# Row maxima written straight into the first group's query operand, and each block of weighted values issued in two parts

**Profile.** One profiled execution on the slowest core, in us unless ns is written; L12 is line 12 of the kernel. 1 busy time (PEld: TensorE's weight loads), 2 busy tenths in 40 slices (PEclk: granted clock), 3 DMA queues, 4 the chain that ended last, 5 costly groups with the idle time before them and its releaser, 6 DMA issues. The chain is left out here.

```text
span 523.2 us, 12524 instructions
## 1 busy us (share of the span) xinstructions
PE 478.3 (91%) x3679; PEld 371.1 (71%) x3679; DVE 375.2 (72%) x919; ACT 298.0 (57%) x738; POOL 350.0 (67%) x581
## 2 busy tenths in 40 slices
PE   3589999999999999989999699588999999999994
PEld 2336777776677677766777466346999999999663
DVE  5388688878878878877888878426766568767446
ACT  2115668767767776876787458432555555555310
POOL 5695887778587867857766504777777277157671
PEclk9659999999999999999999889969999999999998
DMA  5431154313222312524321100113444355344532
GB/s 153 113 89 46 37 165 138 87 51 92 54 59 77 90 36 60 184 75 133 88 61 39 30 0 24 43 45 102 124 135 130 110 145 146 96 142 123 151 91 76
DMA packets 55144, 47.62 MB, mean 91 GB/s; under 512 B 7600, under 2 KB 49712, under 8 KB 55088
## 3 DMA queue, kind: packets, MB, share of 16 engines
q1 hardware_dynamic: 50992, 38.53, 26.5%
q0 software_dynamic: 4096, 8.40, 5.4%
HBM read 16.35 MB, written 17.43 MB: 65 GB/s over the span
## 5 line engine op out<-in xcount | busy, mean ns | idle before, releaser
L834 DVE TENSOR_REDUCE MX<-ps 128x2 f32<-128x512 f32 x256 | 169.6, 687 | 51.3 <-PE ps L1117 48.4
L544 ACT ACTIVATE PR<-ps 128x512 f32<-128x512 f32 x256 | 146.8, 597 | 71.1 <-PE ps L1134 69.8
L1117 PE MATMUL ps<-KZ,QK 96*128 96x512 f32 x256 | 119.9, 475 | 12.6 <-DVE MX L834 7.5
L1134 PE MATMUL ps<-QK,KZ 104*128 104x256 f32 x512 | 114.6, 308 | 4.1 <-DMA QK<-MT 2.5
L1134 PEld LDWEIGHTS ps<-QK,KZ 104*128 104x128 f32 x512 | 89.9, 191 | 36.7 <-issue 17.3
L1380 PE MATMUL ps<-tok,VX 128*128 128x128 f32 x680 | 90.1, 276 | 2.1 <-DVE VX L1027 1.9
L408 POOL DMA_INDIRECT PR<-ys,SLOT x64 | 63.0, 984 | 42.6 <-DMA ys<-late 22.5
L439 POOL TENSOR_SCALAR KZ<-QK,cst 128x256 fp32r<-128x256 f32 x192 | 88.6, 477 | 0.0
L1380 PEld LDWEIGHTS ps<-tok,VX 128*128 128x128 f32 x680 | 82.6, 192 | 2.9 <-DVE VX L1027 2.8
L391 POOL DMA_INDIRECT xs<-XN,SLOT x64 | 62.8, 981 | 19.6 <-issue 19.6
L1117 PEld LDWEIGHTS ps<-KZ,QK 96*128 96x128 f32 x256 | 51.0, 200 | 30.2 <-DVE MX L834 13.4
(11 more groups left out here) (125 smaller groups left out, 632.0 us busy)
## 6 DMA issues: line engine op xcount, KB each, us to landing
QK<-HL SPq DMA_DIRECT2D x192, 64.0 KB, 2.0
HL<-xs SPq DMA_DIRECT2D x27, 192.0 KB
ys<-late SPq DMA_DIRECT2D x27, 192.0 KB
xs<-XF SPq DMA_DIRECT2D x8, 512.0 KB, 3.7
up_raw<-in_w_up SPq DMA_DIRECT2D x9, 256.0 KB, 2.8
out<-X SPq DMA_DIRECT2D x8, 256.0 KB, 2.7
xs<-XF SPq DMA_DIRECT2D x3, 448.0 KB, 3.4
dn_raw<-in_w_down SPq DMA_DIRECT2D x9, 128.0 KB, 2.6
```

The costliest lines, as they stand in the source:

```text
L544: act.activation(PR[:, h % 8, :, :], ps[:, SB + (pb + h) % 3, :].rearrange("p (a t) -> p a t", a=TT), ACT.Exp, scale=SCALE).then_inc(ex_ok, 1)
L834: dve.tensor_reduce(MX[:, qt, 2 * hp:2 * hp + 2], ps[:, SA + u % 2, :].rearrange("p (h k) -> p h k", h=2), op=ALU.max, axis=AX.X).then_inc ...
L1117: mm(ps[:, SA + u % 2, :], QK[0:KA, pa, 0, g, qt * P:(qt + 1) * P], KZ[0:KA, pa, g, j:j + 2, :], start=True, stop=True).then_inc(sa_ok, 1)
L1134: last = mm(ps[:, SB + (pb + h) % 3, kt * S:(kt + 1) * S], KZ[0:KB, pb, g, j, kt * P:(kt + 1) * P], QK[0:KB, pb, 0, g, :], start=True, sto ...
```

**Starting point.**

| | before |
|---|---|
| median of 3 runs | 524.31 us (522.38 to 524.96) |
| profiled execution, its time | 525.02 us |
| its span in the trace | 523.2 us |
| mean granted TensorE clock | 0.957 of full speed |
| TensorE busy | 478.3 us, 91% |
| VectorE busy | 375.2 us, 72% |
| ScalarE busy | 298.0 us, 57% |
| GpSimd busy | 350.0 us, 67% |

**Computes.**

```python
q = rope(xn @ Wq + bq); k = rope(xn @ Wk + bk); v = xn @ Wv + bv   # 16 heads of 8
scores = einsum('bhqd,bhkd->bhqk', q, k) / sqrt(8)
attn = softmax(scores, axis=-1)
x = x + einsum('bhqk,bhkd->bhqd', attn, v) @ Wo + bo
gates = sigmoid(xn2 @ Wg); vals, idx = top_k(gates, 2); vals /= vals.sum()
x = x + (shared(xn2) + sum_e w[t, e] * (silu(xn2 @ We1[e]) * (xn2 @ We3[e])) @ We2[e]) / 3
```

**Patch.** The maxima are moved onto output partitions 96 to 127 by plain matmuls with the identity, and ScalarE copies them into rows 96 to 127 of the first group's query operand itself. One broadcast transfer copies these 32 rows to the other three groups. The masks, now one set per group, select a group's own rows in the padded keys, and a head's matmul takes all 128 rows. The first four heads wait for ScalarE's copy only, the others for the transfer. Each block of weighted values is issued in two parts, by halves of the keys, with a head and a unit between them (after the last one only a head).

```diff
-                    for g in range(G):
-                        sp.dma_start(QK[KA:KB, ph, 0, g, :].bitcast(F32), MT[8 * g:8 * g + 8, :].bitcast(F32)).then_inc(sh_ok[g], 16)
+                    sp.dma_start(QK[KA:P, ph, 0, 1:G, :].bitcast(F32),
+                                 QK[KA:P, ph, 0, 0:1, :].bitcast(F32).broadcast_to([P - KA, G - 1, S])).then_inc(sh_ok, 16)
...
                 def maxima_evac():
                     act.wait_ge(mt_ok, i + 1)
-                    if not isinstance(i, int) or i >= 1:
-                        for g in range(G):
-                            act.wait_ge(sh_ok[g], 16 * i)
-                    act.activation(MT[:, :], ps[0:32, PM, 0:S], ACT.Copy).then_inc(mts_ok, 1)
+                    act.activation(QK[KA:P, ph, 0, 0, :], ps[KA:P, PM, 0:S], ACT.Copy).then_inc(mts_ok, 1)
...
-            def heads_out(b, pb, g):
+            def heads_out(b, pb, g, kt):
...
-                for kt in range(TT):
-                    for j in range(J):
-                        last = mm(ps[32 * j:32 * j + 32, PU, (g % 2) * S:(g % 2 + 1) * S],
-                                  VX[:, pb, kt, G * g + j, :], PR[:, (G * g + j) % 8, kt, :],
-                                  start=kt == 0, stop=kt == TT - 1)
-                last.then_inc(pv_ok, 1)
+                for j in range(J):
+                    last = mm(ps[32 * j:32 * j + 32, PU, (g % 2) * S:(g % 2 + 1) * S],
+                              VX[:, pb, kt, G * g + j, :], PR[:, (G * g + j) % 8, kt, :],
+                              start=kt == 0, stop=kt == TT - 1)
+                if kt == TT - 1:
+                    last.then_inc(pv_ok, 1)
...
-                    if h % J == 0:
-                        pe.wait_ge(sh_ok[h // J], (b + 1) * 16)
+                    if h == 0:
+                        pe.wait_ge(mts_ok, b + 1)
+                    elif h == J:
+                        pe.wait_ge(sh_ok, (b + 1) * 16)
...
-                                  KZ[0:KB, pb, g, j, kt * P:(kt + 1) * P], QK[0:KB, pb, 0, g, :],
+                                  KZ[:, pb, g, j, kt * P:(kt + 1) * P], QK[:, pb, 0, g, :],
...
-                        last = pe.transpose(ps[0:32, PM, a * P:(a + 1) * P],
-                                            MHL[:, a, :, :, :].rearrange("p g l j -> p (g l j)").bitcast(F32), ident)
+                        last = mm(ps[KA:P, PM, a * P:(a + 1) * P],
+                                  MHL[:, a, :, :, :].rearrange("p g l j -> p (g l j)").bitcast(F32), ident,
+                                  start=True, stop=True)
...
-                unit(1); head(1); maxima_rows(); heads(2)
-                unit(2); head(2); unit(3)
+                unit(1); head(1); maxima_rows(); heads(2, 0)
+                unit(2); head(2); heads(2, 1); unit(3)
...
-                unit(7); heads(3); head(7)
-                unit(8); head(8)
+                unit(7); heads(3, 0); head(7)
+                unit(8); heads(3, 1); head(8)
...
-                unit(11); heads(0); head(11)
+                unit(11); heads(0, 0); head(11)
...
-                unit(12); attention_T(); head(12)
+                unit(12); heads(0, 1); attention_T(); head(12)
...
-                unit(15); heads(1); head(15); gate_logits()
+                unit(15); heads(1, 0); head(15); heads(1, 1); gate_logits()
```

More of the change, by code:

```diff
@@ L44 @@
 KA = 96
-KB = 104
 NBUF = 3
@@ L53 @@
 C_MASK = C_IDENT + P
-C_BEFORE = C_MASK + J
+C_BEFORE = C_MASK + G * J
 C_ONES = C_BEFORE + P
@@ L97, in layer_kernel @@
         MHL = sb("MHL", [P, TT, G, 2, J], F32R)
-        MT = sb("MT", [32, S], F32R)
         PR = sb("PR", [P, 8, TT, S])
@@ L183, in layer_kernel @@
         mts_ok = sem("mts_ok")
-        sh_ok = [sem(f"sh_ok{g}") for g in range(G)]
+        sh_ok = sem("sh_ok")
         sb_ok = sem("sb_ok")
@@ L223, in layer_kernel, with mask @@
         ident = cst[:, C_IDENT:C_IDENT + P]
-        def mask(j):
-            return cst[:, C_MASK + j:C_MASK + j + 1]
+        def mask(g, j):
+            return cst[:, C_MASK + g * J + j:C_MASK + g * J + j + 1]
         before = cst[:, C_BEFORE:C_BEFORE + P]
@@ L436, in pad_keys @@
                 pool.tensor_tensor(KZ[:, pf, g, 0, :], QK[:, pf, 1, g, :].bitcast(F32),
-                                   mask(0).broadcast_to([P, S]), op=ALU.mult)
+                                   mask(g, 0).broadcast_to([P, S]), op=ALU.mult)
                 for j in range(1, J):
                     last = pool.tensor_scalar(KZ[:, pf, g, j, :], QK[:, pf, 1, g, :].bitcast(F32),
-                                              mask(j), 1.0, ALU.mult, ALU.mult)
+                                              mask(g, j), 1.0, ALU.mult, ALU.mult)
                 last.then_inc(kz_ok, 1)
@@ L1071, in _ @@
             pe.wait_ge(cst_ld, 16)
-            def heads_out(b, pb, g):
+            def heads_out(b, pb, g, kt):
                 dyn = not isinstance(b, int)
-                pe.wait_ge(ex_ok, b * H + 4 * g + 4)
-                if g == 0:
+                if kt == 0:
+                    pe.wait_ge(ex_ok, b * H + 4 * g + 4)
+                if g == 0 and kt == 0:
                     pe.wait_ge(vx_ok, b + 1)
@@ L1080, in heads_out @@
                         pe.wait_ge(ut_ok, b * 2)
-                if g == 2:
+                if g == 2 and kt == 0:
                     pe.wait_ge(ut_ok, b * 2 + 1)
-                for kt in range(TT):
-                    for j in range(J):
-                        last = mm(ps[32 * j:32 * j + 32, PU, (g % 2) * S:(g % 2 + 1) * S],
-                                  VX[:, pb, kt, G * g + j, :], PR[:, (G * g + j) % 8, kt, :],
-                                  start=kt == 0, stop=kt == TT - 1)
-                last.then_inc(pv_ok, 1)
+                for j in range(J):
[4 more added lines that the diff above has]
+                    last.then_inc(pv_ok, 1)
             def count_routes(g, bank_):
@@ L1275, in gate_logits, with heads @@
                     last.then_inc(g_ok, 1)
-                def heads(g):
+                def heads(g, kt):
                     if g >= 2 and tail:
-                        heads_out(t, (ph - 1) % NBUF, g)
+                        heads_out(t, (ph - 1) % NBUF, g, kt)
                     elif g < 2 and scores:
-                        heads_out(i, ph, g)
+                        heads_out(i, ph, g, kt)
                 def routing_rows():
@@ L1436, in constants @@
         c[p, C_IDENT + p] = 1.0
[L1437 to L1440, removed]
+        for g in range(G):
+            if p < KA:
+                c[p, C_MASK + g * J + p % 32 // DH] = 1.0
+            elif (p - KA) // (2 * J) == g:
+                c[p, C_MASK + g * J + p % J] = 1.0
         c[p, C_BEFORE + p + 1:C_BEFORE + P] = 1.0
```

**Outcome.** The edit cost 2.8% of the run time.

| | before | after |
|---|---|---|
| median of the runs | 524.63 us (522.38 to 528.38, 6 runs) | 538.90 us (538.20 to 541.26, 6 runs) |
| ratio to before | | 1.0284, 95% interval 1.0252 to 1.0315 |
| profiled execution, its time and span | 525.02, 523.2 us | 541.26, 539.4 us |
| mean granted TensorE clock | 0.957 | 0.957 |
| TensorE busy | 478.3 us | 501.4 us |

The change costs 14.3 us by the medians, 14.9 us by the ratio. The granted clock is the same, VectorE has the same work, and TensorE is busy 23 us longer.

What follows compares the result with a forecast made beforehand. TensorE was taken to set the pace in attention. 524.3 us + 26 (cuts) + 3.5 (maxima) - 2 (transfers) - 10 (absorbed) gave about 541 us, lowered to 539 us; range 522 to 553 us.

Steps and rivals of the forecast that it cites:

- What bounds the kernel: Attention stage: TensorE sets the pace, busy 115.79 of 120 us, so work added to its order is paid nearly in full.
- The cost of a cut: Blocks of weighted values in attention: cutting one in two costs TensorE about 0.4 us, 26 us for 64 blocks.
- entering costs 0.2 us: Unit ahead of a block of weighted values: it holds TensorE 0.44 us where 0.24 us is usual elsewhere.
- The second stagger: Within a block of weighted values: some 0.15 us of its 1.00 us is stagger, paid again by a second part.
- What is absorbed: Attention stage: shorter parts feed VectorE and ScalarE more evenly and part of TensorE's waits goes; 10 us of gross cost absorbed.
- The even feeding: Attention stage: shorter parts feed VectorE and ScalarE more evenly; they had waited 18.3 and 24.5 us for TensorE in 120 us.
- The maxima: Maxima in each batch: four plain float32 matmul instructions instead of two transposes, 0.22 us more, 3.5 us over 16 batches.
- what the transfers give back: Copy of the maxima to the groups: one broadcast transfer instead of four, none before the first group, may return 2 us.
- The way to the other side: Block entries and exits: only waits for VectorE's banks, vanishing when parts are spread; about 517 us; faster given 0.16.
- The gross cost: What the change adds to TensorE's order in attention: 26 us for 64 cuts and 3.5 us for the maxima.
- the lowering by 2.8 us: Whole sum: about 541 us set to 539 us, as the entry cost may partly be a wait that exists anyway.

Runs made afterwards that it cites:

- the run that held them apart: Against the changed kernel: all blocks of weighted values whole, each where its second part stood, so group 2's block no longer directly follows the maxima; 531.09 us, ratio 1.0112.

**Why the sum came out right while two of its terms were too large.**

The main cause: cutting the 64 blocks of weighted values in two made TensorE, which sets the pace of the attention stage, go in and out of column strips twice as often for them. (A strip is 32 output columns of its array, and a block fills four of them.) With the blocks made whole again and all else of the change kept, the kernel took 525.3 us instead of 538.9 us (ratio to before 1.0018 instead of 1.0284); with the cuts alone in the old kernel it took 535.6 us.

- What bounds the kernel: right. The forecast had TensorE set the pace in attention, busy 115.79 of 120 us. After the change it is busy 119.46 of 120 us, VectorE and ScalarE are busy no more than before there (92.78 and 86.34 us, against 96.31 and 87.46), and 15 batches take 282.0 us instead of 268.8 us.
- The cost of a cut: right in kind, too large in size. The forecast had 0.2 us for entering, 0.1 us for leaving and 0.15 us for a second stagger (what a block takes beyond the work of one strip); it put 0.4 us and 26 us in all, though its terms add up to 0.45 us and 28.8 us. The trace after shows 0.08, 0.10 and 0.14 us, 0.32 us a cut and 20.5 us in all. The term that was mis-sized is the entry, "entering costs 0.2 us". It was read from one unit that started after a wait for VectorE and held TensorE for 0.44 us. Such a unit is slow in any case: with the block moved away from behind it, as in the kernel with three of four blocks late, it held TensorE for 0.33 us (152.12 to 152.45). So the entry is 0.08 to 0.11 us, not 0.2 us.
- The second stagger: the size came out (0.14 us against 0.15 us), its working did not. The forecast took 0.21 us for an instruction of 256 columns "by the 0.24 us spacing", but a head is two of them and holds TensorE for 0.24 us. That a strip needs 0.21 us for one shows only in the halves: a whole block less a half is 1.00 less 0.57 us, two instructions per strip. This hit was luck.
- What is absorbed: right in kind, too large in size. The forecast gave 10 us back, without a working. With whole blocks the kernel is 0.0266 of 524 us, 13.9 us, faster than with cuts, so of 20.5 us some 6.6 us were absorbed. The traces show where. In six batches in the middle of the stage (about 90 to 205 us) TensorE with whole blocks waits twice per batch for ScalarE, 0.21 and 0.26 us. There four cuts lengthen a batch by 0.64 us (18.76 to 19.40 us) and not by 1.28 us, and both waits are gone. With only the two blocks cut that stand within 7 us ahead of these waits, the batch is not longer at all (18.73 us); with the other two cut, one behind the waits and one 13 us ahead of them, it takes 19.41 us and the waits stay. In the five later batches, without such waits, four cuts cost 1.33 us (17.85 to 19.18 us), 0.33 us each. Over all 15 spacings the traces differ by 13.4 us, where 60 cuts at 0.32 us would be 19.2 us. The even feeding came about (VectorE's longest wait between 120 and 240 us fell from 1.9 to 0.8 us) and brought nothing more that the runs show, since the engines it feeds don't set the pace.
- The maxima: right for their matmuls, open for what the transfers give back. The forecast had 0.22 us a batch, 3.5 us, for plain matmuls in place of transposes, less 2 us for the transfers. The traces show 0.19 us a batch, 3.0 us; the heads' waits of 4.1 us, 2.5 us of them for the copy, are gone. With whole blocks the net is 0.9 us (ratio 1.0018, interval 0.9996 to 1.0040), not told apart from none, which would leave some 2 us given back; between the two kernels with cuts it is 3.0 us (1.0284 against 1.0226, intervals that overlap slightly), which would leave nothing.
- The way to the other side, in which entries and exits were only waits for VectorE's banks and vanish when the parts are spread: it did not happen. Entry and exit stand in the timeline after where TensorE is shown to wait for nothing, 0.32 us ahead of a half block and 0.34 us behind it instead of 0.24 us.

The terms add up to 541.8 us (the forecast wrote 541), set to 539 us, and 538.9 us was measured. The gross cost was 5.5 us too large and what is absorbed 3.4 us too large; the two errors mostly cancelled, and the lowering by 2.8 us, made because the entry might partly be a wait that exists anyway, took off the rest. So the hit is better than the reading behind it, and in part luck.

The Trainium skill, page "TensorEngine Tiling (Array Packing)", section "Key Properties", says that "Changing tiling mode (not just tile) drains the TensorE". The trace agrees in kind: 0.08 us on the way into four column strips and 0.10 us on the way out, each over the usual 0.24 us. That it is a drain isn't shown: at the way in the weights also come late (the load for a block starts with its first matmul, both at 152.32, where a head's load starts 0.23 us ahead of it, 151.77 and 152.00), and no run tells the two apart. The same section says that different tiles can load weights and multiply in parallel. The trace agrees: the sixteen 256-column instructions of a block took 1.00 us, 0.06 us each, where the two of a head hold TensorE for 0.24 us, 0.12 us each. The maxima's matmuls in the last strip are issued between those of the block, and the two together took 0.99 us (170.17 to 171.16), where a half block alone took 0.57 us and the maxima alone, in the run that held them apart, 0.55 us.

Rivals that the runs put aside: late results (three of four blocks a head and a unit later, but whole, took 527.5 us, although ScalarE waited 14.2 us for them against 10.7 us in the changed kernel), and the maxima's new path as the main cause (above). That cutting groups 2 and 1 alone cost 7.0 us and groups 3 and 0 alone 4.5 us fits the waits above: the blocks of groups 3 and 0 are those shortly ahead of them. Why the block of group 2, 13 us ahead, takes nothing off them stays open. A small cost of lateness stays open: some 1.7 us by the ratios (1.0051 against 1.0018), not told from none, and in the traces 0.43 us a batch in the later batches (18.28 against 17.85 us).

**What to carry to other kernels.**

On the engine that sets the pace, count how often it changes between full-array and column-strip matmuls: each return trip cost 0.18 us here besides the second stagger of 0.14 us, so strip work belongs together, small pieces such as the maxima included. What a piece of extra work costs depends on what the pacing engine does behind it: two cuts shortly ahead of its waits of 0.21 and 0.26 us were free in the batches that had them, and two cuts elsewhere cost 0.65 us a batch. So the budget is those of the pacing engine's own waits that stand shortly behind the added work, and not their sum: with whole blocks TensorE was idle for 9.4 us in 260 us, with cuts still for 4.9 us, of which one wait for VectorE near the end of the stage was 3.8 us. That spreading a block pays where one of the fed engines sets the pace is an expectation; no run shows it. And a transition is sized against neighbours of the same form, an instruction after a wait against another one after a wait (0.44 against 0.33 us here, and not against 0.24 us).

**What the runs showed of the hardware that was not expected.**

- A matmul whose output lies in one 32-partition strip pays for entry and exit by itself: the maxima's four instructions took 0.55 us alone and lengthened the unit behind them to 0.34 us, and holding them apart from the block cost 3.2 us by the ratios (1.0112 against 1.0051). Next to a block they share its trip: the two took 1.42 us together and 0.55 and 1.00 us apart.
- As transposes into partitions 0 to 31 the maxima had no such entry: the head ahead of them held TensorE for 0.23 us (167.13 to 167.36), and 0.32 to 0.33 us ahead of the plain matmuls into partitions 96 to 127 (169.85 to 170.17, 165.00 to 165.33). The runs changed kind and place together, so which of the two does it is open. An entry may also stand behind the transposes, where the block follows: the two held TensorE for 0.31 us (164.47 to 164.78).
- A head on 128 rows holds TensorE for 0.24 us (140.72 to 140.96), as one on 104 rows did before (154.03 to 154.27).
